# The gates of a mixture-of-experts layer as one product of 512 moving tokens, turned back by small transposes

## The chip, the cores and the metric

The kernel is one program on one core of a Trainium2 chip. The metric is the device time of one execution in microseconds, the median of several; smaller is better. Beside the times there is one execution taken by the hardware profiler, from which all rows below come.

## What is computed

The input is x of 4 x 1024 tokens with 128 channels, all in fp32. Three blocks follow each other, each on a layer norm of x: half of a mixture-of-experts layer, causal attention with 16 heads of width 8 (rotation on half of each head's channels), and half of the same mixture-of-experts layer again. The change touches the mixture-of-experts layer only:

```python
def ffn(x, gate_w, gate_b, expert_w, expert_b):      # x: b, 1024, 128; 8 experts
    gate = einsum('bsd,ed->bse', x, gate_w) + gate_b
    _, idx = top_k(gate, 2)
    counts = zeros(8).at[idx.reshape(-1)].add(1.0)
    expert_out = relu(einsum('bsd,ehd->bseh', x, expert_w) + expert_b)
    return einsum('bseh,e->bsh', expert_out, counts) / idx.size

x = x + 0.5 * ffn(layernorm(x), ...)
x = x + attention(layernorm(x), ...)
x = x + 0.5 * ffn(layernorm(x), ...)
```

The counts of how often each expert was picked are taken over all 4096 tokens, so no expert product can be weighted before the gates of all tokens are there.

## The kernel before

The program is written out by hand, engine by engine, with semaphores. Tokens lie in 32 tiles of 128, four tiles make a chunk of 512, and two chunks a pair: `it` counts the pairs (0 to 3) and `p` the chunk in a pair. Three "fronts" normalize and transpose x: front 0 ahead of the first mixture-of-experts layer, front 1 ahead of attention, front 2 ahead of the last layer. Fronts 0 and 2 hold the gates; they are what changes.

In front 0 or 2, one chunk passes these stations:

- VectorE takes the statistics of a pair (L786 to L796), GpSimd the inverse deviations (L511), VectorE writes the normalized chunk to `xn[p]` (L803, four instructions of 128 columns).
- TensorE transposes its four tiles into a bank of PSUM, `work[p]` (L1045, `transpose_chunk`). Each is one pass: a weight load of the tile's 128 columns and 128 moving columns of the identity.
- ScalarE copies the bank twice: to `xnt[p]`, which the gates read (L661), and with one added to `xnt_all`, which the experts read later (L664). Both are in `copy_transposed`.
- TensorE multiplies (L1053, `gate_products`): for each of the four tiles the 128 tokens are the standing operand and the gates' weights `gw` (128 x 8) move. A product of fp32 runs as two passes, so this is eight passes, each with a weight load of 128 columns and 8 moving columns. The result of a tile is 128 tokens x 8 experts in bank 4, `gate_ps`.

`ffn_front` sets the order on TensorE: the transposes of one chunk always stand ahead of the gates of the chunk before it. After the last gates VectorE adds the biases for all tiles at once (L816), finds the two best experts (L824 to L848), counts them (L852), TensorE sums the counts over partitions (L1081), and VectorE scales the experts' weights (L862). Only then do the expert products start (L1098: 128 passes of 512 moving columns in each layer). In front 0 the two products of L1108 and the weight products of L1075 stand between the gates and L1081 on TensorE.

Front 2 comes in two halves: the pairs 0 and 1, then the output products of attention's last batch (L1221, which wait for data that comes back over DMA and is multiplied by VectorE at L980), then the pairs 2 and 3.

Attention lies between. Its passes on TensorE: L1192 (scores, 50 rows of the array), L1178 (maxima, 48 rows), L1161 (128 rows, 32 columns) and L1210 (values, 128 rows, 32 columns, four of them side by side).

Of the kernel before, what the change touches and what calls it, by code (L numbers as in the profile page):

```python
# [26 lines left out]
ds = bass.ds  # L27

P = 128
B, T, C = 4, 1024, 128  # L30
H, L, DH = 16, 64, 8
DHE = DH // 2
E = 8
# [5 lines left out]
PAIRS = N_TOK // (2 * CH)  # L39
# [121 lines left out]
def atleast(eng, sem, value):  # L161

    if isinstance(value, int) and value <= 0:
        return
    eng.wait_ge(sem, value)


def reached(eng, sem, count):


    eng.wait_ge(sem, count + 1)
# [8 lines left out]
def build(nc, x, wq_t, wk_t, wv_t, q_c, q_e, k_c, k_e, v_up, wc, gate_wt, gate_b, exp_wt, exp_bt,  # L180
          cos, sin, out):
    ctx = ExitStack()
    with ctx:
        def sb(name, shape, dt=F32):
            return ctx.enter_context(nc.sbuf_tensor(name, shape, dt))

        def sem(name):
            return ctx.enter_context(nc.semaphore(name))

        def sem2(name):  # L190
            return [sem(f"{name}{p}") for p in range(2)]
# [3 lines left out]
        bank = [banks[:, i, :] for i in range(8)]  # L195
# [2 lines left out]
        work = bank[5:8]  # L198
        qk_ps = [bank[i][:] for i in (2, 3, 4)]
        gate_ps = bank[4]  # L200
        xnt_ps = bank[0:2]
        v_ps = bank[6:8]
        w_prod_ps = {"q": bank[7][:, 0:CH // 2], "k": bank[7][:, CH // 2:CH], "v": bank[7][:, 0:C]}
# [3 lines left out]
        ident = sb("ident", [P, P])  # L207
# [7 lines left out]
        gw = sb("gw", [P, E])  # L215
# [16 lines left out]
        xnt = [sb(f"xnt{p}", [P, CH]) for p in range(2)]  # L232
# [12 lines left out]
        prob = sb("prob", [P, N_PBUF, CH])  # L245
# [3 lines left out]
        rot_a, rot_b = [prob[:, p, :] for p in range(2)], prob[:, 2, :]  # L249
        rest = [[prob[:, i, :] for i in pair] for pair in ((3, 4), (5, 10))]  # L250
        cos_sb, sin_sb = (prob[:, 2 * i:2 * i + 2, :].rearrange("p a t -> p (a t)") for i in (3, 4))
        den = sb("den", [P, DEN_W])
        rec = sb("rec", [P, DEN_W])
        pmax = sb("pmax", [P, HG, KT, 4])
# [36 lines left out]
        tp_ready = {f: sem2(f"tp_ready_{f}") for f in range(3)}  # L291
        xnt_ready = {f: sem2(f"xnt_ready_{f}") for f in range(3)}
        xnt_saved = {f: sem2(f"xnt_saved_{f}") for f in (0, 2)}
        gates_ready = {f: sem2(f"gates_ready_{f}") for f in (0, 2)}
        cnt_ready = {f: sem(f"cnt_ready_{f}") for f in (0, 2)}
        cnt_sum = {f: sem(f"cnt_sum_{f}") for f in (0, 2)}
# [11 lines left out]
        v_ready = sem2("v_ready")  # L308
# [344 lines left out]
        def _(act):  # L653
# [3 lines left out]
            def copy_transposed(f, it, p):  # L657
                reached(act, tp_ready[f][p], it + 1)

                reached(act, v_ready[p] if f == 1 else gates_ready[f][p], it)  # L660
                nc.scalar.copy(xnt[p][:], xnt_ps[p] if f == 1 else work[p][:]).then_inc(xnt_ready[f][p], 1)  # L661
                if f != 1:

                    nc.scalar.activation(xnt_all[:, it * 2 * CH + p * CH:it * 2 * CH + (p + 1) * CH], work[p][:],  # L664
                                         ACT.Identity, bias=ones[:, 0:1]).then_inc(xnt_saved[f][p], 1)

            def front(f):
                for it in range(0, PAIRS):
                    for p in range(2):
                        copy_transposed(f, it, p)  # L670

            def normalize(n):

# [33 lines left out]
            for side, n in enumerate("qk"):  # L707
                src = w_prod_ps[n].rearrange("p (g m r i d) -> p g m r i d", g=G, m=2, r=2, i=2)
                for kind, (r, d) in enumerate(((0, 0), (0, DHE), (1, DHE))):
                    for m in range(2):  # L710
                        ins = nc.scalar.copy(w_qk[:, kind, side, :, :, :, m], src[:, :, m, r, :, d:d + DHE])
# [3 lines left out]
            chunks = 2 * PAIRS  # L715
            for n in range(chunks - 2):
                normalize(n)
            copy_transposed(1, 0, 0)
            for n in range(chunks):
                if n + 1 < chunks:  # L720
# [45 lines left out]
            for h in range(2):  # L766
                copy_outputs(N_GROUP - 1, (N_GROUP - 1) % N_RING, (N_GROUP - 1) // N_RING, h)

            front(2)


        @block.vector
# [264 lines left out]
        def _(pe):  # L1037
            def transpose_chunk(f, it, p):
                pe.wait_ge(xn_ready[f][p], it + 1)
                reached(pe, xnt_ready[f][p], it)  # L1040
                if f != 1:
                    reached(pe, xnt_saved[f][p], it)
                src, dst = (xn_second[2 * it + p], xnt_ps[p]) if f == 1 else (xn[p], work[p])
                for t in range(TPC):
                    ins = nc.tensor.transpose(dst[:, t * P:(t + 1) * P], src[:, t, :], ident[:])  # L1045
                ins.then_inc(tp_ready[f][p], 1)

            def gate_products(f, it, p):

                reached(pe, xnt_ready[f][p], it + 1)  # L1050
                tile = it * 2 * TPC + p * TPC
                for t in range(TPC):
                    ins = nc.tensor.matmul(gate_ps[:, ds((tile + t) * E, E)], xnt[p][:, t * P:(t + 1) * P], gw[:],  # L1053
                                           start=True, stop=True)
                ins.then_inc(gates_ready[f][p], 1)

            def ffn_front(f, start=0, end=PAIRS):

                transpose_chunk(f, start, 0)
                if end - start > 1:  # L1060
                    for it in range(start, end - 1):
                        transpose_chunk(f, it, 1)
                        gate_products(f, it, 0)
                        transpose_chunk(f, it + 1, 0)
                        gate_products(f, it, 1)
                transpose_chunk(f, end - 1, 1)
                for p in range(2):
                    gate_products(f, end - 1, p)

            def weight_product(n):  # L1070

# [35 lines left out]
            for s in range(2):  # L1107
                nc.tensor.matmul(bank[s][:], ones[:], ews[:, 4 * s:4 * s + 4, :].rearrange("p e c -> p (e c)"),  # L1108
                                 start=True, stop=True).then_inc(spread_sum, 1)
# [207 lines left out]
```

## Time and profile before

| | us |
|---|---|
| median of 3 runs | 655.73 |
| lowest and highest | 654.46, 655.80 |
| the profiled execution's own time | 657.87 |
| its span, first to last instruction | 656.1 |
| TensorE busy | 610.2 (93%) |
| VectorE busy | 539.2 (82%) |
| ScalarE busy | 386.5 (59%) |
| GpSimd busy | 189.2 (29%) |

PE is TensorE's matmuls and PEld its weight loads, DVE is VectorE, ACT ScalarE, POOL GpSimd, SP the engine that issues the DMAs. Lines such as L1053 are lines of the kernel before. A matmul record lasts from its start to the end of its trip through the array, so records of successive passes overlap; what a pass costs in a stream is the step from one start to the next. The granted clock is given as a share of 2.4 GHz: 1.00, or 0.50 which is 1.2 GHz.

### The profile page before, as it was taken

To read this page: it belongs to the slowest core of one execution; us is meant where nothing else is said; L and a number is where in the kernel's file an instruction comes from. 1 tells how busy PE (TensorE), PEld (TensorE's weight loads), DVE (VectorE), ACT (ScalarE), POOL (GpSimd) and SP (SyncE) were. 2 spreads that over 40 slices of the span, in tenths; PEclk is the share of its full clock that TensorE was granted. 3 is DMA by queue.
4 is the path that set the end of the run, shared out by engine and by line. 5 is a ranking of instruction groups with operands and counts; after the bars stand their busy time and mean duration, and the time that the engine had idled before them with its cause. 6 is when DMAs were issued, how large, how long until landed. Compare 5 with 4: busy or idle time off the path is not lost.

```text
span 656.1 us, 14123 instructions
## 1 busy us (share of the span) xinstructions
PE 610.2 (93%) x5352; PEld 302.1 (46%) x5352; DVE 539.2 (82%) x1137; ACT 386.5 (59%) x767; POOL 189.2 (29%) x310
## 2 busy tenths in 40 slices
PE   2999998989999999999999999999999988759995
PEld 1955444643444444444444444444444344654442
DVE  6657987799779999999999999999999346554775
ACT  1400226840569888888988888898888945120000
POOL 4102585970122222222222312222231214100121
PEclk9979999975579999999999999999999978557998
DMA  9200000449202111211211111121110241200111
GB/s 280 53 0 0 1 0 0 124 120 226 62 2 59 51 31 44 59 38 27 58 49 29 47 54 42 29 59 46 26 52 11 69 118 32 65 0 10 39 32 48
DMA packets 28740, 34.40 MB, mean 52 GB/s; under 512 B 9984, under 2 KB 19968, under 8 KB 28672
## 3 DMA queue, kind: packets, MB, share of 16 engines
q1 hardware_dynamic: 28672, 33.50, 18.7%
q8 instruction: 42, 0.69, 0.4%
q14 instruction: 26, 0.21, 0.1%
HBM read 22.11 MB, written 10.75 MB: 50 GB/s over the span
## 4 chain that ended last, share of the span: by engine, by line
PE 79%; DVE 12%; ACT 3%; issue 2%; DMA 2%; SPq 1%; POOL 0%; POOLq 0%; DVEq 0%; ACTq 0%
PE banks L1210 24%; PE banks L1098 18%; PE banks L1192 18%; PE banks L1178 9%; DVE pmax L965 5%; PE banks L1053 4%; PE banks L1174 2%; PE banks L1045 2%; PE banks L1221 2%; DVE prob L952 1%; PE banks L1161 1%; DVE stats L786 1%; DVE prob L950 1%; SPq L426 1%; ACT parts L696 1%
## 5 line engine op out<-in xcount | busy, mean ns | idle before, releaser
L965 DVE TENSOR_REDUCE pmax<-banks 128x1 f32<-128x512 f32 (+2 forms) x576 | 350.7, 682 | 15.2 <-PE banks L1178 14.9
L753 ACT ACTIVATE prob<-banks 128x512 f32<-128x512 f32 x576 | 312.3, 607 | 63.0 <-PE banks L1192 56.5
L1178 PE MATMUL banks<-stack_k,stack_q 48*128 48x128 bf16 (+2 forms) x1280 | 198.2, 275 | 1.2 <-DVE pmax L965 1.2
L1192 PE MATMUL banks<-stack_q,stack_k 50*128 50x512 bf16 (+3 forms) x768 | 193.0, 336 | 0.3 <-DVE pmax L965 0.2
L1210 PE MATMUL banks<-prob,v_st 128*32 128x256 f32 (+2 forms) x2304 | 187.6, 398 | 0.5 <-POOL prob L628 0.5
L628 POOL TENSOR_SCALAR_AFFINE_SELECT prob<-prob 128x512 f32<-128x512 f32 x128 | 79.5, 639 | 217.2 <-ACT prob L753 217.1
L1098 PE MATMUL banks<-ews,xnt_all 128*128 128x512 f32 x256 | 116.4, 618 | 2.5 <-DVE ews L862 2.5
L1192 PEld LDWEIGHTS banks<-stack_q,stack_k 50*128 50x128 bf16 x768 | 57.2, 95 | 133.0 <-ACT prob L753 110.0
L1178 PEld LDWEIGHTS banks<-stack_k,stack_q 48*128 48x128 bf16 x1280 | 88.4, 97 | 22.6 <-DVE pmax L965 13.2
L1098 PEld LDWEIGHTS banks<-ews,xnt_all 128*128 128x128 f32 x256 | 50.6, 199 | 66.0 <-issue 64.6
L905 DVE SCALAR_TENSOR_TENSOR x_sb<-banks,x_sb 128x512 f32<-128x512 f32 x64 | 43.8, 684 | 34.6 <-PE banks L1098 34.6
L1210 PEld LDWEIGHTS banks<-prob,v_st 128*32 128x32 f32 x2304 | 46.0, 109 | 54.4 <-issue 41.0
L552 POOL TENSOR_TENSOR x_sb<-x_sb,acc 128x512 f32<-128x512 f32 x16 | 20.3, 1266 | 122.4 <-DVE acc L905 122.3
L1174 PE MATMUL banks<-mask_k,mask_q 64*128 64x256 bf16 x256 | 52.2, 287 | 0.6 <-DMA stack_k<-parts_dram 0.5
L1045 PE MATMUL banks<-ident,xn 128*128 128x128 f32 x72 | 18.3, 413 | 18.8 <-DVE xn L803 18.8
L905 DVE SCALAR_TENSOR_TENSOR acc<-banks,acc 128x512 f32<-128x512 f32 x48 | 32.7, 681 | 0.0
L615 POOL CAST m_split<-neg_max 128x16 bf16<-128x16 f32 x32 | 6.3, 196 | 89.6 <-DVE neg_max L972 89.6
L661 ACT COPY xnt<-banks 128x512 f32<-128x512 f32 x24 | 13.9, 584 | 27.1 <-PE banks L1045 27.1
L1053 PEld LDWEIGHTS banks<-gw,xnt 128*128 128x128 f32 x128 | 28.8, 332 | 1.6 <-ACT xnt L661 1.5
L1053 PE MATMUL banks<-gw,xnt 128*128 128x8 f32 x128 | 27.6, 348 | 1.1 <-ACT xnt L661 1.1
L1127 PE MATMUL banks<-xnt,w_qk 128*128 128x512 f32 x48 | 22.3, 601 | 2.5 <-DVE prob L946 2.2
L1045 PEld LDWEIGHTS banks<-ident,xn 128*128 128x128 f32 x72 | 13.9, 229 | 20.9 <-issue 12.5
(99 smaller groups left out, 393.9 us busy)
## 6 DMA issues: line engine op xcount, KB each, us to landing
stack_q<-parts_dram SPq DMA_DIRECT2D x32, 96.0 KB
stack_k<-parts_dram SPq DMA_DIRECT2D x32, 96.0 KB
parts_dram<-parts SPq DMA_DIRECT2D x3, 768.0 KB, 6.3
parts_dram<-parts SPq DMA_DIRECT2D x9, 256.0 KB, 6.4
x_sb<-x SPq DMA_DIRECT2D x4, 512.0 KB, 6.1
stack_q<-parts_dram SPq DMA_DIRECT2D x32, 64.0 KB
stack_k<-parts_dram SPq DMA_DIRECT2D x32, 64.0 KB
y_dram<-y_sb SPq DMA_DIRECT2D x64, 32.0 KB
```

Source lines behind the costliest of these rows:

```text
L628: ins = nc.gpsimd.affine_select(out=tiles, in_=tiles, compare_op=ALU.is_ge, fill=0.0, base=0, pattern=[[0, HG], [1, P]], channel_multiplie ...
L753: nc.scalar.activation(prob[:, s % N_PBUF, :], st_ps[index % N_RING][:], ACT.Exp, scale=SCALE).then_inc(exp_done, 1)
L905: nc.vector.scalar_tensor_tensor(out=total, in0=products, scalar=0.0, in1=total, op0=ALU.max, op1=ALU.add).then_inc(exp_used[f][s], 1)
L965: ins = nc.vector.tensor_reduce(pmax[:, j, qt:pieces[-1][0] + 1:step, c:c + 1], work[w][:].rearrange("p (a t) -> p a t", t=tiles * P), AX. ...
L1045: ins = nc.tensor.transpose(dst[:, t * P:(t + 1) * P], src[:, t, :], ident[:])
L1053: ins = nc.tensor.matmul(gate_ps[:, ds((tile + t) * E, E)], xnt[p][:, t * P:(t + 1) * P], gw[:], start=True, stop=True)
L1098: ins = nc.tensor.matmul(bank[4 * s + t][:], xnt_all[:, token:token + P], ews[:, 4 * s:4 * s + 4, :].rearrange("p e c -> p (e c)"), start= ...
L1127: nc.tensor.matmul(qk_ps[i], w_qk[:, i, :, :, :, :, :].rearrange("p s g h d j -> p (s g h d j)"), xnt[p][:], start=True, stop=True).then_i ...
L1174: nc.tensor.matmul(work[w][:].rearrange("p (a s t) -> p s a t", s=2, t=HALF_ROWS)[:, part, :, :], mask_q[own, part, :], mask_k[own, part, ...
L1178: ins = nc.tensor.matmul(work[w][:, col:col + tiles * P], stack_q[r][rows, j // 2, qt * P:(qt + 1) * P], stack_k[r][rows, j // 2, k0 * P:( ...
L1192: ins = nc.tensor.matmul(st_ps[index % N_RING][:, col:col + w], stack_k[r][rows, j // 2, kt * P:(kt + 1) * P], stack_q[r][rows, j // 2, q: ...
L1210: ins = nc.tensor.matmul(y_ps[q // CH][j * HROW:(j + 1) * HROW, q % CH:q % CH + w], v_st[r][:, kt, j, :], prob[:, (HG * b + j) % N_PBUF, c ...
```

## The change

The gates of a chunk are computed with the operands exchanged. `gw` (8 columns) stands and the chunk's 512 tokens move, in one product (two passes), which leaves 8 experts x 512 tokens in a bank of PSUM, `turned_ps[p]` (bank 2 or 7). ScalarE copies these 8 rows to `turned[p]` in SBUF. Four small transposes (8 rows x 128 columns each, against an 8 x 8 identity) bring them back to 128 tokens x 8 experts in `gate_ps`, where everything after reads them as before. The small transposes of a chunk stand two chunks behind its large ones. On ScalarE the new copy of a chunk stands behind the two copies of the next chunk.

```diff
+        turned_ps = [bank[2], bank[7]]
+        turned = [prob[:, 10 + p, :] for p in range(2)]
...
-                reached(act, v_ready[p] if f == 1 else gates_ready[f][p], it)
+                if f == 1:
+                    reached(act, v_ready[p], it)
+                else:
+                    atleast(act, turned_ready[f][p], it)
...
+            def copy_turned(f, it, p):
+                act.wait_ge(turned_ready[f][p], it + 1)
+                reached(act, gates_ready[f][p], it)
+                nc.scalar.copy(turned[p][0:E, :], turned_ps[p][0:E, :]).then_inc(turned_copied[f][p], 1)
+
+            def front(f, start=0, end=PAIRS):
+                for n in range(2 * start, 2 * end):
+                    copy_transposed(f, n // 2, n % 2)
+                    if n > 2 * start:
+                        copy_turned(f, (n - 1) // 2, (n - 1) % 2)
+                copy_turned(f, end - 1, 1)
...
-            front(2)
+            front(2, 0, B - 2)
+            front(2, B - 2, B)
...
             def gate_products(f, it, p):
                 reached(pe, xnt_ready[f][p], it + 1)
+                atleast(pe, turned_copied[f][p], it)
+                nc.tensor.matmul(turned_ps[p][0:E, :], gw[:], xnt[p][:], start=True,
+                                 stop=True).then_inc(turned_ready[f][p], 1)
+
+            def turn_gates(f, it, p):
+                pe.wait_ge(turned_copied[f][p], it + 1)
                 tile = it * 2 * TPC + p * TPC
                 for t in range(TPC):
-                    ins = nc.tensor.matmul(gate_ps[:, ds((tile + t) * E, E)], xnt[p][:, t * P:(t + 1) * P], gw[:],
-                                           start=True, stop=True)
+                    ins = nc.tensor.transpose(gate_ps[:, ds((tile + t) * E, E)], turned[p][0:E, t * P:(t + 1) * P],
+                                              ident[0:E, 0:E])
                 ins.then_inc(gates_ready[f][p], 1)
...
+                chunks = [(n // 2, n % 2) for n in range(2 * start, 2 * end)]
+                for i in range(len(chunks) + 2):
+                    if i < len(chunks):
+                        transpose_chunk(f, *chunks[i])
+                    if 0 < i <= len(chunks):
+                        gate_products(f, *chunks[i - 1])
+                    if i > 1:
+                        turn_gates(f, *chunks[i - 2])
```

TensorE at the start of front 0, before: four transposes of a chunk (L1045), then the four products (L1053, 128 x 8 each) of the chunk before it.

```order
L1045 MATMUL banks<-ident,xn0 128x128 x4
L1045 MATMUL banks<-ident,xn1 128x128 x4
L1053 MATMUL banks<-gw,xnt0 128x8 x4
L1045 MATMUL banks<-ident,xn0 128x128 x4
L1053 MATMUL banks<-gw,xnt1 128x8 x4
L1045 MATMUL banks<-ident,xn1 128x128 x4
```

The same place after (L1061 is the old L1045, L1068 the new product, L1075 the small transposes out of `turned`, which lies in `prob`):

```order
L1061 MATMUL banks<-ident,xn0 128x128 x4
L1061 MATMUL banks<-ident,xn1 128x128 x4
L1068 MATMUL banks<-xnt0,gw 8x512
L1061 MATMUL banks<-ident,xn0 128x128 x4
L1068 MATMUL banks<-xnt1,gw 8x512
L1075 MATMUL banks<-ident,prob 128x8 x4
L1061 MATMUL banks<-ident,xn1 128x128 x4
L1068 MATMUL banks<-xnt0,gw 8x512
L1075 MATMUL banks<-ident,prob 128x8 x4
```

Four products of 8 moving columns became one of 512, and behind it stand four small transposes of the chunk before that.

ScalarE at the same place, before, and then after (L678 is the new copy; L669 and L672 are the old L661 and L664):

```order
L661 COPY xnt<-banks 128x512 [waits gates_ready_01,tp_ready_01]
L664 ACTIVATE xnt_all<-banks,ones 128x512
L661 COPY xnt<-banks 128x512 [waits gates_ready_00,tp_ready_00]
L664 ACTIVATE xnt_all<-banks,ones 128x512
```

```order
L669 COPY xnt<-banks 128x512 [waits tp_ready_01]
L672 ACTIVATE xnt_all<-banks,ones 128x512
L678 COPY prob<-banks 8x512 [waits gates_ready_00,turned_ready_0_0]
L669 COPY xnt<-banks 128x512 [waits turned_ready_0_0,tp_ready_00]
L672 ACTIVATE xnt_all<-banks,ones 128x512
L678 COPY prob<-banks 8x512 [waits gates_ready_01,turned_ready_0_1]
```

From the second chunk on ScalarE has three instructions per chunk in place of two, and the third waits for TensorE's product of the chunk before.

## Rows read from the trace of the kernel before

**Rows 1.** Page: TensorE's busy share and granted clock (tenths) in 40 slices.

```profile
PE   2999998989999999999999999999999988759995
...
PEclk9979999975579999999999999999999978557998
```

**Rows 2.** Chain that ended last, front 0: start us, us, what held the end.

```profile
16.95 0.95 PE banks L1045 x4
17.91 1.51 PE banks L1053 x8
...
30.17 3.23 PE banks L1053 x16
...
33.49 0.44 DVE gates L816
...
39.44 0.62 DVE counts L852
```

**Rows 3.** The same chain, the ends of front 2's halves.

```profile
560.86 3.21 PE banks L1053 x16
564.07 3.76 PE banks L1221 x16
...
579.63 3.23 PE banks L1053 x16
```

**Rows 4.** Timeline: start us, us, engine, line, out<-in, shapes, count [idle before].

```profile
16.80 1.10 PE L1045 MATMUL banks<-ident,xn 128*128 128x128 f32 x4
17.49 1.83 PEld L1053 LDWEIGHTS banks<-gw,xnt 128*128 128x128 f32 x8
...
17.94 0.59 ACT L661 COPY xnt<-banks 128x512 f32<-128x512 f32 x1 [1.26 <-PE banks L1045]
18.42 0.69 ACT L664 ACTIVATE xnt_all<-banks,ones 128x512 f32<-128x512 f32 x1
...
45.15 0.34 PEld L1098 LDWEIGHTS banks<-ews,xnt_all 128*128 128x128 f32 x1 [0.52 <-issue]
46.00 0.34 PEld L1098 LDWEIGHTS banks<-ews,xnt_all 128*128 128x128 f32 x1 [0.52 <-issue]
...
59.03 0.19 PEld L1098 LDWEIGHTS banks<-ews,xnt_all 128*128 128x128 f32 x1 [0.24 <-issue]
59.46 0.19 PEld L1098 LDWEIGHTS banks<-ews,xnt_all 128*128 128x128 f32 x1 [0.24 <-issue]
```

**Rows 5.** Line L1053: durations in ns, min/median/max, of loads and matmuls.

```profile
L1053 PEld LDWEIGHTS banks<-gw,xnt x128: 287/333/338, 15.1 to 582.4; 128*128 128x128 f32 x128
L1053 PE MATMUL banks<-gw,xnt x128: 218/361/381, 15.1 to 582.5; 128*128 128x8 f32 x128
```

**Rows 6.** Timeline of attention, where passes of other array shapes follow each other.

```profile
175.25 0.29 PE L1161 MATMUL banks<-ident_bf,m_split 128*32 128x128 bf16 x1
...
175.47 0.60 PE L1192 MATMUL banks<-stack_q,stack_k 50*128 50x512 bf16 x1
175.47 0.61 PE L1178 MATMUL banks<-stack_k,stack_q 48*128 48x128 bf16 x4
```

**Rows 7.** Windows: us; busy (count) of PE, PEld, DVE, ACT, POOL; granted clock; DMA.

```profile
28.00:32.00 4.00, 4.00 (x21) 4.00 (x21) 0.87 (x4) 2.29 (x5) 0.00 (x0) 1.00 0.03 6
...
576.00:580.00 4.00, 4.00 (x22) 4.00 (x21) 0.00 (x0) 1.51 (x3) 0.00 (x0) 0.50 0.00 0
...
165.00:188.00 23.00, 22.85 (x163) 8.88 (x161) 16.40 (x27) 12.90 (x24) 3.84 (x8) 0.50 0.11 37
188.00:211.00 23.00, 22.97 (x295) 10.33 (x291) 22.09 (x38) 20.53 (x41) 6.10 (x13) 1.00 0.16 43
```

**Rows 8.** Timeline of front 2, its first gates, and between its halves.

```profile
555.26 1.73 PE L1053 MATMUL banks<-gw,xnt 128*128 128x8 f32 x8
...
563.29 0.69 DVE L980 TENSOR_TENSOR y_sb<-y_sb,acc 128x512 f32<-128x512 f32 x1 [5.03 <-DMA acc<-rec_dram]
564.03 3.49 PEld L1221 LDWEIGHTS banks<-wc_sb,y_sb 128*128 128x128 f32 x16
```

More of the change, by code:

```diff
@@ L293, in build @@
         xnt_saved = {f: sem2(f"xnt_saved_{f}") for f in (0, 2)}
+        turned_ready = {f: sem2(f"turned_ready_{f}_") for f in (0, 2)}
+        turned_copied = {f: sem2(f"turned_copied_{f}_") for f in (0, 2)}
         gates_ready = {f: sem2(f"gates_ready_{f}") for f in (0, 2)}
@@ L665, in copy_transposed @@
                                          ACT.Identity, bias=ones[:, 0:1]).then_inc(xnt_saved[f][p], 1)
[L667 to L670, printed above, removed]
+            def copy_turned(f, it, p):
[8 more added lines that the diff above has]
+                copy_turned(f, end - 1, 1)
             def normalize(n):
@@ L1050, in gate_products @@
                 reached(pe, xnt_ready[f][p], it + 1)
+                atleast(pe, turned_copied[f][p], it)
[3 more added lines that the diff above has]
+                pe.wait_ge(turned_copied[f][p], it + 1)
                 tile = it * 2 * TPC + p * TPC
                 for t in range(TPC):
-                    ins = nc.tensor.matmul(gate_ps[:, ds((tile + t) * E, E)], xnt[p][:, t * P:(t + 1) * P], gw[:],
-                                           start=True, stop=True)
+                    ins = nc.tensor.transpose(gate_ps[:, ds((tile + t) * E, E)], turned[p][0:E, t * P:(t + 1) * P],
+                                              ident[0:E, 0:E])
                 ins.then_inc(gates_ready[f][p], 1)
             def ffn_front(f, start=0, end=PAIRS):
[L1059 to L1068, printed above, removed]
+                chunks = [(n // 2, n % 2) for n in range(2 * start, 2 * end)]
[6 more added lines that the diff above has]
+                        turn_gates(f, *chunks[i - 2])
             def weight_product(n):
```

## The prediction

> **What bounds the kernel now.** I read the page's slices first: TensorE is busy at nine tenths nearly throughout, but its granted clock dips in three places [rows 1], and the last of them covers front 2. Next the chain that ended last. In front 0 it runs through TensorE alone from the first transposes to the last gates: per chunk 0.95 us of L1045 and 1.51 us of L1053, 2.46 us together, until L1053 ends at 33.40 and VectorE's gates start at 33.49 [rows 2]. In both halves of front 2 it does the same, and the first half hands straight to L1221 at 564.07 [rows 3]. So in both fronts every microsecond that TensorE takes more or less moves the end, and the twelve passes of a chunk are what counts.
>
> At which clock do they run? In front 2 the windows grant 0.50, which is 1.2 GHz. In front 0 the same column reads 1.00 [rows 7], but the durations deny it: the eight loads of L1053 step by (1.83 - 0.33) / 7 = 0.214 us [rows 4, 5], twenty-one to twenty-two passes fill 4 us there as in front 2 [rows 7], and 16 passes of L1053 hold the chain for 3.23 us in either [rows 2, 3]. I take both fronts as running at the low level. All this happens with TensorE booked 4.00 of 4.00 us, so full records alone do not lift the clock here.
>
> **The change part by part, at the low level, per chunk.**
>
> Large transposes: unchanged, four steps of (1.10 - 0.46) / 3, about 0.213 us, so 0.85 us, with 0.46 us for the last record's own length; the steps equal those of the loads [rows 4].
>
> Removed: eight passes of L1053, 8 x 0.214 = 1.71 us by themselves, 1.51 us as the chain books them because one step is shared with the transposes [rows 2]. They cost a weight load each, not their 8 columns.
>
> Added, the product: two passes of 512 moving fp32 columns. The nearest rows are the expert passes, which step by 46.00 - 45.15 = 0.85 us at the low level and by 0.43 us at the high one [rows 4]. Two are 1.71 us. Its own load is 8 columns wide and can lie under the pass before it: nothing. So the product alone costs as much as all eight passes that it replaces. With 8 of 128 columns standing a pass might be cheaper in principle; L1210's four-side-by-side passes are not, so I leave it.
>
> Added, the small transposes: four passes, each with a load of 128 columns over 8 rows. By L1053's loads (same columns, same type) 4 x 0.214 = 0.85 us. The ends: if a load of 8 rows were half as dear, 0.43 us; if load and matmul didn't overlap, 4 x 0.361 = 1.44 us by the matmul's record [rows 5]. I take 0.85, since the steps of L1053 show the same pattern of a long load and a short matmul. The Trainium skill ("TensorE: Matmul & The Clock Gate", LDWEIGHTS) says that a load's time goes by its columns and not by its rows. No run here shows a load of 8 rows; by that rule 0.85 stands and the lower end falls away.
>
> Added, the handovers. Each chunk now changes the shape of the array three times: 128 x 128 for the large transposes, 128 rows x 8 columns for the product, 8 rows for the small ones. Attention shows what such a change costs at the low level: L1161 (128 rows x 32 columns, 128 bf16 columns moving) starts at 175.25, L1192 (50 rows) at 175.47. The pass itself takes about 0.10 us, as the steps of L1178 show ((0.61 - 0.31) / 3); 0.11 us is left [rows 6]. Front 0 gets 19 such changes, the halves of front 2 seven and nine. The lower end is 0. The upper end adds a load of 128 columns that can no longer hide under the pass before it, about 0.13 us in each of 16 chunks, 2.1 us. I take 0.11. The Trainium skill ("TensorEngine Tiling (Array Packing)", Key Properties) states that changing the tiling mode drains TensorE, which speaks against this change; the row above agrees in kind, and without the drain the sum would be that of the second case below.
>
> Added, ScalarE's copy: one COPY of 512 columns, by L661 0.59 us [rows 4]. ScalarE spends 0.59 + 0.69 us per chunk now and would spend under 1.9 us, while TensorE's chunk takes more than three. Behind its wait for the product stand the next chunk's two copies, which cannot start before the next large transposes are done anyway, and these come on TensorE after that product. So it hides, and TensorE finds `turned` ready. Only at a front's end does TensorE see it: the last small transposes wait about 0.6 us from the last product, of which those of the chunk before (0.85 us) cover all. DMAs are not touched.
>
> The sum, counting what TensorE has to issue from the first common moment on:
>
> - Front 0, from the third chunk's transposes at 16.80: 6 x 0.85 + 7 x 1.71 + 8 x 0.85 = 23.9 us, ending at 40.7 where it now ends at 33.4: +7.3. With 19 changes x 0.11: +9.4.
> - Front 2, first half. TensorE frees L1221 at 564.03, and VectorE's L980 is done at 563.29 + 0.69 = 563.98 [rows 8]. These two tie now, so nothing covers a later front. The first product can start where the first gates do now, at 555.26 [rows 8], and ends at 557.0. After it come 2 large sets, 3 products and 4 small sets, 10.2 us; with two tenths for the normalized data that the third chunk waits for, that is 567.5 against 564.07 [rows 3]: +3.5. With 7 changes: +4.3.
> - Front 2, second half, now ending at 582.86 [rows 3]: the same passes, +3.6; with 9 changes: +4.6.
>
> Together 7.3 + 3.5 + 3.6 = 14.4 us without the changes of shape, 18.3 us with them. VectorE's chain from gates to counts (33.49 to 40.06) only moves, in both layers, and the experts behind it [rows 2]. The profiled execution would go from 657.87 to 676.2; the median of the runs stands 2.1 us lower, and from 655.73 it becomes **674.0 us**.
>
> **The rivals.**
>
> *Second case: low clock, handovers free.* 655.73 + 14.4 = 670.1 us. It holds if a load of the next shape runs while the last pass streams. The row of L1161 speaks against it.
>
> *Third case: low clock, and the turning back dearer.* If the small transposes cost their whole 0.36 us each, the sum grows by 16 x 0.59 = 9.4 us: 683 us. With only the exposed loads it is 676.
>
> *Fourth case, the other side: the clock rises in the fronts.* The old front hardly streams: 8 moving columns against a load of 128. The new one streams 512 columns for half of its time. Attention shows both levels under full records: 0.50 from 165 to 188 with 22.85 of 23 us booked, then 1.00 with the same mix [rows 7]. If the product's passes wake the clock, a chunk costs 0.43 + 0.86 + 0.43 + 0.33 = 2.05 us at the high level against 2.46 now. Each front first pays its low stretch, because front 2's halves both start after waits and front 0 at the program's start. With the rise one chunk into front 0, at 20.5, 5 large sets, 6 products, 7 small sets and 16 changes of shape are left: 5 x 0.43 + 6 x 0.86 + 7 x 0.43 + 16 x 0.11 = 12.1 us. It ends at 32.6, 0.8 us sooner, or 2.6 us sooner with free handovers. Each half of front 2 has two dear chunks (+1.3 each) ahead of two cheap ones: +0.5 and +0.9, and L1221 gives back 1 to 1.7 us. The sum lies between -5 and +4, about 0: 651 to 660 us. It is faster only if the rise comes by the second product in front 0 and within the first half of front 2. Against it: 23 us of booked attention passes at 0.50, streams of 512 columns among them, did not lift it [rows 7], and the new product uses 8 of 128 columns of the array. The Trainium skill ("TensorE: Matmul & The Clock Gate", the HAM clock gate) says that the half clock is the default and that activity releases it. Taken for this product, it is this fourth case; front 0's full records at 0.214 us per pass don't bear it out for short passes.
>
> That the change would not do what it says is not likely: the rows of the order show the new passes where they are meant to be.
>
> **How the numbers follow.** Low clock with paid handovers 0.52 (674.0), low clock with free ones 0.22 (670.1), dearer turning 0.08 (676 to 683), the rise 0.18 (651 to 660). Later work falls at other moments of the clock's changes, above all the low stretch of attention's start and the experts' first passes (0.85 us instead of 0.43 per pass), which I put at 2 us either way. The range that leaves out no more than two tenths is 660 to 681 us. A measurement of this kernel can tell about 0.2% from no change, that is 1.3 us. Only the fourth case reaches there: faster 0.08, within 0.2% 0.06, slower 0.86.
>
> **What would show it.** In the chain of the changed kernel, front 0 should end near 42.8 us, not 33.4; the product's passes should start 0.85 us apart, the small transposes' loads 0.21 us apart, and between product and small transposes about 0.11 us should be left over. L1221 should start near 568.3 plus front 0's delay of 9.4. ScalarE should never end a wait of the small transposes except at a front's end. It would be wrong if the product's passes start 0.43 us apart (fourth case), or if small transposes step well under 0.2 us at 0.50 of the clock.

## The result: the clock rose in the fronts, and the kernel became faster

The changed kernel takes 648.3 us (median of 5 runs, 647.74 to 651.41), the kernel before 655.58 us in the same comparison. The ratio is 0.9915, 95% interval 0.9889 to 0.9941. I had forecast 674.0 us and slower. Timed twice more on other occasions the ratio was 0.9934 (0.9908 to 0.9960) and 0.9926 (0.9901 to 0.9951): the gain is about 0.7 to 0.8%, near 5 us.

The profiled execution took 648.27 us, its span is 646.5 us. The clock in the page's slices, against [rows 1]:

```profile
PEclk9979999985699999999999999999999988978999
```

The dip that covered front 2 is mostly gone, and the one at attention's start is shallower. The chain that ended last, in front 0 (columns as in [rows 2]; L1061 is the old L1045, L1068 the new product, L1075 the small transposes, L832 the old L816):

```profile
15.08 1.88 PE banks L1068 x2
16.96 1.05 PE banks L1061 x4
18.00 1.81 PE banks L1068 x2
19.81 0.40 PE banks L1075 x4
20.21 0.59 PE banks L1061 x4
20.80 0.96 PE banks L1068 x2
21.75 0.34 PE banks L1075 x4
22.09 0.59 PE banks L1061 x4
...
30.60 0.58 ACT prob L678
31.19 0.04 issue
31.23 0.42 PE banks L1075 x4
...
31.75 0.44 DVE gates L832
...
37.70 0.61 DVE counts L868
```

Two products cost 1.88 and 1.81 us, the later ones 0.95 to 0.97 us: the same passes in about half the time. From 20 us on a chunk costs 22.09 - 20.21 = 1.88 us (large transposes 0.59, product 0.96, small transposes 0.34) where it cost 2.46 [rows 2], and VectorE's gates start at 31.75 instead of 33.49. At the end of the front TensorE waits for ScalarE's last copy, which the forecast had covered at the low clock.

Front 2, its windows (columns as in [rows 7]), first half and second half:

```profile
545.80:549.00 3.20, 3.12 (x10) 1.53 (x10) 1.54 (x8) 1.97 (x4) 2.03 (x2) 0.50 0.16 21
549.00:555.80 6.80, 6.00 (x31) 2.40 (x30) 1.81 (x8) 4.67 (x9) 0.00 (x0) 1.00 0.59 150
564.00:569.40 5.40, 5.22 (x15) 2.35 (x16) 3.29 (x13) 3.00 (x6) 0.68 (x1) 0.50 0.00 0
569.50:574.60 5.10, 4.72 (x26) 1.90 (x24) 0.00 (x0) 3.60 (x7) 0.00 (x0) 1.00 0.00 0
```

In this profile each half starts at 0.50 (TensorE had waited 1.74 and 4.75 us for VectorE just before) and reaches 1.00 some 3 and 5 us after its first transposes. Between the halves, where TensorE and VectorE tied before [rows 8]:

```profile
555.30 0.41 PE L1075 MATMUL banks<-ident,prob 8*128 8x8 f32 x4 [0.33 <-ACT prob L678]
556.13 0.69 DVE L996 TENSOR_TENSOR y_sb<-y_sb,acc 128x512 f32<-128x512 f32 x1 [5.32 <-DMA acc<-rec_dram]
556.88 0.97 PEld L1241 LDWEIGHTS banks<-wc_sb,y_sb 128*128 128x128 f32 x8 [1.26 <-DVE y_sb L996]
```

The first half ends 1.2 us too soon to be of use: the data of the DMA comes last now. Its gain arrives another way, as the output products (L1241, the old L1221) run at the high level, 0.97 us for 8 loads against 3.49 for 16. The other 8 follow at 558.27, and all are loaded 2.4 us after the first one starts.

Where the 9.6 us between the two spans went, stage by stage, from the starts in the two timelines (before, after):

| stage | before | after | difference |
|---|---|---|---|
| start to front 0's gates on VectorE | 33.49 | 31.75 | -1.7 |
| those gates to the first expert pass | 8.96 | 8.96 | 0 |
| first expert pass to the first transposes of front 1 | 59.50 | 58.33 | -1.2 |
| front 1 and the maxima, to attention's first exponential | 64.59 | 66.07 | +1.5 |
| attention's first group | 29.78 | 24.63 | -5.2 |
| groups 2 to 15 | 322.20 | 322.12 | -0.1 |
| last group, to front 2's first transposes | 34.80 | 34.02 | -0.8 |
| front 2, to its gates on VectorE | 29.63 | 28.78 | -0.9 |
| those gates to the end | 73.1 | 71.8 | -1.3 |

The largest single item lies in attention, which the change does not touch. So the first question for the experiments was how much of all this belongs to the change.

### The profile page after: what moved, and what is told of

Same layout as the page of the kernel before. It is cut to its first block, busy times and chain, and to the rows that moved or that the text cites. A ratio compares the mean times of both kernels' runs of the same rounds, so it can differ in the third digit from the quotient of the medians.

```text
span 646.5 us, 14100 instructions
## 1 busy us (share of the span) xinstructions
PE 594.3 (92%) x5320; PEld 273.5 (42%) x5320; DVE 538.6 (83%) x1137; ACT 394.5 (61%) x783; POOL 190.3 (29%) x310
## 4 chain that ended last, share of the span: by engine, by line
PE 77%; SPq 7%; DVE 6%; DMA 4%; ACT 2%; issue 2%; POOL 1%; POOLq 0%; DVEq 0%; ACTq 0%
PE banks L1230 24%; PE banks L1212 18%; PE banks L1118 18%; PE banks L1198 9%; SPq L398 3%; SPq L407 2%; PE banks L1194 2%; PE banks L1068 2%; PE banks L1061 1%; DMA acc<-rec_dram 1%; PE banks L1241 1%; PE banks L1181 1%; DVE pmax L981 1%; DVE stats L802 1%; DMA den<-y_sb 1%
## 5 line engine op out<-in xcount | busy, mean ns | idle before, releaser
L1198 PE MATMUL banks<-stack_k,stack_q 48*128 48x128 bf16 (+2 forms) x1280 | 195.4, 272 | 1.4 <-DVE pmax L981 1.4
L1212 PE MATMUL banks<-stack_q,stack_k 50*128 50x512 bf16 (+3 forms) x768 | 190.4, 332 | 0.9 <-DMA stack_q<-m_parts 0.7
L1230 PE MATMUL banks<-prob,v_st 128*32 128x256 f32 (+2 forms) x2304 | 184.9, 393 | 0.5 <-POOL prob L633 0.5
L1118 PE MATMUL banks<-ews,xnt_all 128*128 128x512 f32 x256 | 113.9, 607 | 2.8 <-DVE ews L878 2.8
L1061 PE MATMUL banks<-ident,xn 128*128 128x128 f32 x72 | 14.8, 350 | 18.8 <-DVE xn L819 18.8
L692 ACT ACTIVATE y_sb<-x_sb,shift,rstd 128x128 f32<-128x128 f32 x24 | 9.9, 483 | 22.8 <-POOL shift L568 22.8
L669 ACT COPY xnt<-banks 128x512 f32<-128x512 f32 x24 | 13.9, 585 | 15.8 <-PE banks L1061 15.8
L601 POOL TENSOR_TENSOR parts<-prob,parts 128x512 bf16<-128x512 f32 x16 | 21.3, 1352 | 0.9 <-ACT parts L716 0.6
L516 POOL TENSOR_TENSOR rstd<-var_eps,neg_half 128x8 f32<-128x8 f32 x8 | 13.9, 1755 | 25.6 <-DVE var_eps L810 25.6
```

The costliest lines, as they stand in the source:

```text
L601: nc.gpsimd.tensor_tensor(whole[:, 2, s, chunk_cols[p]], rest[p][s], whole[:, 1, s, chunk_cols[p]], ALU.subtract).then_inc(lo_ready, 1)
L1118: ins = nc.tensor.matmul(bank[4 * s + t][:], xnt_all[:, token:token + P], ews[:, 4 * s:4 * s + 4, :].rearrange("p e c -> p (e c)"), start= ...
L1198: ins = nc.tensor.matmul(work[w][:, col:col + tiles * P], stack_q[r][rows, j // 2, qt * P:(qt + 1) * P], stack_k[r][rows, j // 2, k0 * P:( ...
L1212: ins = nc.tensor.matmul(st_ps[index % N_RING][:, col:col + w], stack_k[r][rows, j // 2, kt * P:(kt + 1) * P], stack_q[r][rows, j // 2, q: ...
L1230: ins = nc.tensor.matmul(y_ps[q // CH][j * HROW:(j + 1) * HROW, q % CH:q % CH + w], v_st[r][:, kt, j, :], prob[:, (HG * b + j) % N_PBUF, c ...
```

## The experiments

The theory after the result (P): the product's passes of 512 moving columns lift TensorE's clock in the front they stand in; the rest of the difference is where the clock's changes happen to fall in one execution. The rivals: the short first group belongs to the change (Q); the clock rose because the old passes went, or by the small transposes (R).

**The kernel before, profiled again.** No edit.

> The unchanged kernel, profiled a second time. Theory P: the moments at which TensorE's clock changes are not tied to the kernel's work, so the low stretch at attention's start (140.1 to 187.8 us, 47.8 us long in the first profile) has another length here, 34 to 48 us, and attention's first group takes between 24 and 30 us instead of 29.8. Rival Q: the stretch is tied to the work and comes out the same, 47.8 us within one, and the first group 29.8 us. Time 655.6 either way, ratio 1.000.

Measured: 654.32 us, ratio 0.9993 (0.9966 to 1.0020). Attention's first group took 26.65 us instead of 29.78 with the same program. What differed from the first profile are the weight products behind front 0 and, after them, the start of the experts:

```profile
36.79 3.46 PE L1075 MATMUL banks<-up_q,prob 128*128 128x32 f32 x16
40.06 3.60 PE L1075 MATMUL banks<-up_k,prob 128*128 128x32 f32 x16
43.48 0.57 PE L1081 MATMUL banks<-counts,ones 128*128 128x8 f32 x2
45.20 4.56 PE L1098 MATMUL banks<-ews,xnt_all 128*128 128x512 f32 x5 [1.15 <-DVE ews L862]
```

In the first profile of before the same 32 passes took about 2.3 and 1.95 us:

```profile
36.79 2.29 PE L1075 MATMUL banks<-up_q,prob 128*128 128x32 f32 x16
38.91 1.95 PE L1075 MATMUL banks<-up_k,prob 128*128 128x32 f32 x16
```

In the second profile the clock stayed low, the counts' product waited behind them, and the experts started at 45.20 instead of 42.45. So the kernel before has a loss of 2.75 us that comes and goes, and the 29.78 us of the first profile were the long end of what this kernel's first group takes. That speaks against Q, but does not settle it.

**The new gates in one front only.** The functions of both kernels stand side by side; `NEW` is (0,) in the first run and (2,) in the second.

```diff
+                if f not in NEW:
+                    tile = it * 2 * TPC + p * TPC
+                    for t in range(TPC):
+                        ins = nc.tensor.matmul(gate_ps[:, ds((tile + t) * E, E)], xnt[p][:, t * P:(t + 1) * P], gw[:],
+                                               start=True, stop=True)
+                    ins.then_inc(gates_ready[f][p], 1)
+                    return
...
```

> The new gates in front 0 only, the old ones in front 2. Theory P (the product's passes lift the clock in the front they are in): front 0 ends near 31.7 instead of 33.4 us, the clock rises in it near 20 us, the experts' first slow passes get fewer; front 2 keeps 0.50 and 8.9 us per half as before. Time 655.6 - 1.7 - 0 to 1.7 for the experts' start = 652 to 654. Rival Q (what happens in front 0 also shortens the low stretch at attention's start): 648 to 650, with a first group near 24.6 us.

> The new gates in front 2 only, the old ones in front 0. Theory P: front 0 ends at 33.4 us as before; front 2 rises to 1.00 within each half, L1241's passes (output products) run at the high level; between the halves 1.2 us less, the experts' first slow passes between 0 and 1.7 us less. Time 655.6 - 1.5 to 3 = 652.6 to 654. Rival Q: attention's first group also gets shorter here, then 648 to 650.

Front 0 alone: 652.56 us, ratio 0.9963 (0.9944 to 0.9982). The gates start at 31.59, and the weight products run at the high level, so that the experts start at 40.54:

```profile
33.23 1.87 PE L1104 MATMUL banks<-up_q,prob 128*128 128x32 f32 x16
...
40.54 8.88 PE L1127 MATMUL banks<-ews,xnt_all 128*128 128x512 f32 x13 [1.74 <-DVE ews L880]
```

Against 42.45 and 45.20 in the two profiles of before that is 1.9 or 4.7 us. The time is inside the forecast of P, and the first group, 26.4 us, is not the 24.6 that Q asked for. What P missed here is the experts' first passes, which did not get cheaper: the expert passes took 59.4 us from first to last start, before's 59.1 and 58.5.

Front 2 alone: 656.28 us, ratio 1.0005 (0.998 to 1.003), no change that can be measured. P had forecast 652.6 to 654, so this forecast missed. The first group was 26.8 us, not shorter, as P has it. Front 2 itself took 29.16 us, against 29.63 and 29.61 in before's two profiles (L1077 the product, L1250 the output products):

```profile
553.59 1.02 PE L1077 MATMUL banks<-xnt,gw 128*8 128x512 f32 x2
...
564.63 1.98 PE L1250 MATMUL banks<-wc_sb,y_sb 128*128 128x128 f32 x8 [1.55 <-DVE y_sb L998]
...
573.43 1.79 PE L1077 MATMUL banks<-xnt,gw 128*8 128x512 f32 x2
```

Here the first half ran at the high level from its first product on, although TensorE had waited 1.74 us just before it as well. But what it won was lost again: the second eight output products waited 1.55 us for data that came late over DMA, and the second half began 19.4 us after front 2's first transposes, where before has 19.2. The second half had one dear product and took 9.8 us from its first transposes to VectorE's gates instead of 10.4. In the first profile of the changed kernel it was the other way about: the second half began after 18.3 us and then took 10.5. So front 2 wins 0.5 to 0.9 us in these profiles, too little for the timed runs to show.

Front 0 is the part that is worth something by itself. The full change measures 0.9915 to 0.9934, more than the two parts together (0.9963 x 1.0005 = 0.9968). The first of its three intervals, 0.9889 to 0.9941, lies below that of front 0 alone, 0.9944 to 0.9982, and the two later ones overlap it. Whether front 2 adds more once front 0 is changed as well stays open.

**The old gates, with an idle product ahead of them.**

```diff
+                nc.tensor.matmul(warm_ps[p][0:E, :], gw[:], xnt[p][:], start=True, stop=True)
                 tile = it * 2 * TPC + p * TPC
                 for t in range(TPC):
                     ins = nc.tensor.matmul(gate_ps[:, ds((tile + t) * E, E)], xnt[p][:, t * P:(t + 1) * P], gw[:],
```

> The old gates stay, with their eight passes per chunk, and the new product of 512 moving columns is added ahead of them with a result that nobody reads; nothing is turned back and ScalarE has no third copy. Theory P (passes of 512 moving columns lift the clock even with 8 columns standing): the clock rises in the fronts, a chunk costs about 0.44 + 0.86 + 0.87 = 2.2 us at the high level against 2.45, the time is 650 to 657. Rival R (what lifted the clock was the going of the old passes, or the small transposes): the clock stays low in the fronts, a chunk costs 4.1 us, and 16 chunks x 1.7 make it 680 us.

Measured: 665.26 us (659.87 to 680.03), ratio 1.0133 (1.0087 to 1.0179). The passes in front 0 (L1052 the idle product, L1055 the old gates, L1046 the transposes):

```profile
21.40 1.88 PE L1055 MATMUL banks<-gw,xnt 128*128 128x8 f32 x8
23.13 1.09 PE L1046 MATMUL banks<-ident,xn 128*128 128x128 f32 x4
24.16 1.88 PE L1052 MATMUL banks<-xnt,gw 128*8 128x512 f32 x2
25.96 1.11 PE L1055 MATMUL banks<-gw,xnt 128*128 128x8 f32 x8
26.93 0.64 PE L1046 MATMUL banks<-ident,xn 128*128 128x128 f32 x4
27.50 1.03 PE L1052 MATMUL banks<-xnt,gw 128*8 128x512 f32 x2
...
29.37 0.63 PE L1046 MATMUL banks<-ident,xn 128*128 128x128 f32 x4
```

The clock rises in this front too, near 26 us, with the old passes all in place: 1.88 us becomes 1.03 and 1.11. So it needs neither the going of the old passes nor the small transposes, and R as it was put, a clock that stays low and 680 us, is out. But the product's passes do not always suffice. They lift the clock later than in the changed kernel, and in the second half of front 2 not at all (columns as in [rows 7]):

```profile
574.00:580.00 6.00, 6.00 (x21) 3.35 (x20) 2.36 (x9) 2.26 (x5) 0.00 (x0) 0.50 0.00 0
580.00:590.00 10.00, 10.00 (x27) 4.57 (x25) 0.00 (x0) 2.32 (x4) 0.00 (x0) 0.50 0.00 0
```

My 650 to 657 us missed as well. A chunk costs 25.96 - 21.40 = 4.56 us at the low level and 29.37 - 26.93 = 2.44 at the high one, where I had expected 2.2 and before's chunk costs 2.46. There was nothing to win at the high level and 2.1 us per chunk to lose at the low one: front 0 ended 5.4 us later than before's and front 2 took 7.3 us longer. That the short passes beside the long ones hold the clock back is a likely reading of the second half, and not shown: the moments of the clock's changes move by themselves, and this is one profile.

**The changed kernel again**, and once more beside the candidates below.

> The changed kernel again, timed in more runs. Theory P: its gain over before is front 0's 1.8 us, about 2.7 us in those executions in which before runs the weight products behind front 0 at the low level, 1 us in front 2 and at most 1 to 2 us where the experts start; attention's first group (24.6 us in the first profile, 29.8 in before's) is chance and comes out anywhere from 24.6 to 30. Then the ratio is 0.992 to 0.996. Rival Q: the short first group belongs to the change; it is 24.6 us again and the ratio stays 0.989 to 0.992.

> The changed kernel a third time, on the same chip as the three runs below. Theory P: the ratio to before lies with the two measured so far, 0.9915 and 0.9934, so 0.990 to 0.995, and attention's first group takes anything between 24.6 and 30 us (24.6 and 26.2 in the two profiles so far, against 29.8 and 26.7 in before's). Rival Q (a short first group belongs to the change): below 26 us again.

Measured: 651.56 us, ratio 0.9934 (0.9908 to 0.9960), and 650.36 us, 0.9926 (0.9901 to 0.9951), both ratios within P's. The first groups were 26.23 and 25.61 us: the first is not the 24.6 of Q, the second is below 26 as Q had it. The first of these two profiles has one set of small transposes at 0.50, which prices what the forecast could only bound. The second row is a set at 1.00 from the changed kernel's first profile:

```profile
555.06 0.50 PEld L1075 LDWEIGHTS banks<-ident,prob 8*128 8x128 f32 x4 [1.70 <-issue]
```

```profile
554.56 0.32 PEld L1075 LDWEIGHTS banks<-ident,prob 8*128 8x128 f32 x4 [0.86 <-ACT prob L678]
```

In the first row the loads start 0.107 us apart from the second on, in the second row (0.32 - 0.14) / 3 = 0.06 us.

**The small transposes as plain products**, first with 8 rows, then with everything padded to 128 x 128.

```diff
-                    ins = nc.tensor.transpose(gate_ps[:, ds((tile + t) * E, E)], turned[p][0:E, t * P:(t + 1) * P],
-                                              ident[0:E, 0:E])
+                    ins = nc.tensor.matmul(gate_ps[:, ds((tile + t) * E, E)], turned[p][0:E, t * P:(t + 1) * P],
+                                           ident[0:E, 0:E], start=True, stop=True)
```

```diff
...
-                nc.tensor.matmul(turned_ps[p][0:E, :], gw[:], xnt[p][:], start=True,
+                nc.tensor.matmul(turned_ps[p][:, :], gw_wide[:], xnt[p][:], start=True,
...
+                    ins = nc.tensor.matmul(gate_ps[:, ds((tile + t) * E, E)], turned[p][:, t * P:(t + 1) * P],
+                                           ident[:, 0:E], start=True, stop=True)
```

> The changed kernel, with the small transposes written as plain fp32 products of the same operands (8 rows x 128 columns standing, the 8 x 8 identity moving), so two passes each in place of one. In the changed kernel the small transposes step by 0.06 us at the high clock, where a product's load of 128 rows steps by 0.11. Theory M (a load for a transpose is the cheap one, whatever its rows): these passes step by 0.11 us, eight cost 0.86. Rival N (a load of 8 rows is cheap): they step by 0.06, eight cost 0.49. The chunk grows from 1.88 us to 2.5 (M) or 2.1 (N).

> As the run before it, and the gates' weights stand padded with zeros to 128 columns, so that all of the product, the copy and the turning work on 128 rows and 128 columns and no pass changes the array's shape. Handovers paid (my sum's 0.11 us each): the gap between the product's last pass and the next load, 0.09 us in the changed kernel, and the 0.15 us between large transposes and product are gone, a chunk is 0.3 us shorter than its passes plus handovers, near 0.43 + 0.86 + 0.86 = 2.15 us. Handovers free in the other kernel too: no difference to e6 beyond the loads.

With 8 rows (a single execution, 667.37 us):

```profile
22.07 1.05 PE L1075 MATMUL banks<-ident,prob 8*128 8x8 f32 x8
23.05 0.66 PE L1061 MATMUL banks<-ident,xn 128*128 128x128 f32 x4
23.64 1.02 PE L1068 MATMUL banks<-xnt,gw 128*8 128x512 f32 x2
24.59 1.05 PE L1075 MATMUL banks<-ident,prob 8*128 8x8 f32 x8
25.57 0.66 PE L1061 MATMUL banks<-ident,xn 128*128 128x128 f32 x4
...
566.43 1.88 PE L1068 MATMUL banks<-xnt,gw 128*8 128x512 f32 x2
```

With one shape (a single execution, 655.33 us; L1067, L1074 and L1081 are its transposes, product and turning):

```profile
25.25 0.63 PE L1067 MATMUL banks<-ident,xn 128*128 128x128 f32 x4
25.71 1.02 PE L1074 MATMUL banks<-xnt,gw_wide 128*128 128x512 f32 x2
26.57 0.95 PE L1081 MATMUL banks<-ident,prob 128*128 128x8 f32 x8
27.39 0.64 PE L1067 MATMUL banks<-ident,xn 128*128 128x128 f32 x4
```

A plain pass with 8 rows steps by (1.05 - 0.25) / 7 = 0.11 us, with 0.25 us for the last record's own length. One with 128 rows steps by the same 0.11 (the records of L1081). So the 0.06 us of the changed kernel is the price of a transpose's load, not of few rows (M holds, N falls). The rule of the Trainium skill ("TensorE: Matmul & The Clock Gate", LDWEIGHTS) is that rows don't count, and this step agrees. The chunk is 25.57 - 23.05 = 2.52 us with three changes of shape and 27.39 - 25.25 = 2.14 us without any: 0.38 us for three, 0.13 each, at the high level. At single places: product to turning 0.95 against 0.86, large transposes to product 0.59 against 0.46. The handovers are real. The Trainium skill ("TensorEngine Tiling (Array Packing)", Key Properties) states that a change of the tiling mode drains TensorE, and the 0.13 us agree in kind.

The last row of the run with 8 rows shows something else. In the first half of its front 2 the products still cost 1.88 us at 566.43, some 13 us after the half's first transposes, with eight short passes beside them in every chunk; front 2 took 39.9 us. With one shape they cost 1.02 us in that half from the first one on. Like the second half under the idle product above, this says that two long passes per chunk do not always lift the clock. What decides it stays open, with one profile of each.

**Idle passes where attention starts.**

```diff
                 maxima_unit(k // N_UNIT, k % N_UNIT)
+                idle_pass(0)
```

> The changed kernel, and one pass of 512 moving bf16 columns with a result that nobody reads behind each of the maxima's units ahead of attention's first group, where VectorE sets the pace (0.60 us per unit) and the clock is low. Theory P (the low clock there costs the first group 1.5 to 6.7 us): the clock stays at 1.00 through the prologue, the first group takes 23.1 us, and the time falls by 1.5 to 4 us against the changed kernel: 645 to 649. Rival: the passes come on top of a low clock, a unit takes 0.85 us and the prologue grows by up to 10 us.

The executions fell apart: 651.89 and 652.21 us, and four between 674 and 677 us. The profile is of the first kind. In it the prologue (the maxima ahead of the first group) runs at 1.00, where the changed kernel has 0.50, and the first group takes 24.12 us, where P had 23.1:

```profile
140.00:165.00 25.00, 25.00 (x135) 10.09 (x134) 23.66 (x38) 0.51 (x2) 1.00 (x5) 1.00 0.79 197
```

Even so the two short executions are no faster than the changed kernel, and P's 645 to 649 missed: the stretch from front 1 to the first exponential grew from 66.07 us (64.9 in another profile of the changed kernel) to 69.73. What made the four long ones I don't know; no profile shows one, and it stays open.

**Idle passes ahead of the experts, and ScalarE's table early.** The first edit fills TensorE's wait in VectorE's chain (its four idle passes among the weight products are not shown):

```diff
+                for k in range(13 if f == 2 else 0):
+                    pe.wait_ge(dve, 17 + k)
+                    idle_pass(5)
                 pe.wait_ge(cnt_ready[f], 1)
...
+                for k in range(3):
+                    idle_pass(5)
```

The second moves one cast, and with it the load of the function table:

```diff
+            nc.scalar.copy(ident_bf[:], ident[:]).then_inc(ident_cast, 1)
             front(0)
-            nc.scalar.copy(ident_bf[:], ident[:]).then_inc(ident_cast, 1)
```

> The changed kernel, with single passes of 512 moving bf16 columns whose results nobody reads: four among the weight products behind front 0, one behind each step of VectorE's chain between front 2's last gates and its counts, and three between the counts' product and the first expert product. Theory P (the slow first passes of the experts cost half of the low stretch that they fall in, 1.5 us in the first layer and 1.8 to 3.2 us in the second): the experts of both layers run at 0.43 us per pass from the first one on, their length falls from 57.9 and 56.4 to 57.6 us to about 56.4 and 54.8, and the time by 2.5 to 4 us against the changed kernel. Rival (single spaced passes don't hold the clock): no gain, within 1 us, or a loss where idle passes at the low level delay the counts' product.

> The changed kernel with ScalarE's small cast of the identity moved ahead of its front, so that the load of its function table (1.28 us, on the chain at 13.15 us between the first transposes and the first copy) is done while ScalarE is idle. Expected: the first product starts at 13.8 in place of 15.1 us; whether front 0 ends sooner depends on VectorE, which normalizes the third chunk only at 15.6 to 16.7 us and now sets the start of the third chunk's transposes at 16.9. If VectorE sets it, front 0 gains nothing from the earlier product but the product of the second chunk can run ahead: 0 to 0.6 us; if the table load was what counted, 1.3 us.

> The two edits before this one together, as a candidate that beats both kernels. Theory P: their gains add, 2.5 to 4.5 us against the changed kernel, a ratio to before of 0.984 to 0.989. Rival: as the changed kernel, 0.992.

Measured: 647.88 us, 0.9907 (0.9874 to 0.9940); 650.00 us, 0.9942 (0.9915 to 0.9969); both together 648.44 us, 0.9896 (0.9876 to 0.9916), beside the changed kernel's 650.36 us and 0.9926. The first of them is 2.5 us below it, the lower end of P's 2.5 to 4. The profile of the first of them had a first group of 29.76 us and a span of 651.3 us, with the gates of front 0 as in the changed kernel. So the change does not make the group short, and Q as it was put is out: the low stretch there is as long as before's, 47.8 us:

```profile
175.00:180.00 5.00, 5.00 (x37) 1.65 (x33) 2.85 (x5) 2.20 (x5) 0.66 (x2) 0.50 0.01 2
180.00:185.00 5.00, 5.00 (x44) 1.97 (x40) 2.79 (x5) 2.53 (x5) 1.47 (x3) 0.50 0.00 0
```

The same stretch in the first profile of the changed kernel:

```profile
175.00:180.00 5.00, 5.00 (x71) 2.32 (x66) 4.54 (x9) 4.31 (x9) 1.06 (x3) 1.00 0.01 2
180.00:185.00 5.00, 4.92 (x63) 2.15 (x60) 4.96 (x10) 4.29 (x10) 1.92 (x6) 1.00 0.00 2
```

A weaker Q, that the change makes a short group more likely, is not excluded: the three profiles with the old front 0 and no idle product had 29.8, 26.7 and 26.8 us, those with the new one and no idle passes in attention 24.6 to 29.8. Against a large effect of this kind speaks front 0 alone: it won 2.5 us in all, and its experts' earlier start already accounts for 1.9 or more.

The idle passes do what they are for in the second layer: its expert passes take 54.61 us from first to last start in both profiles that have them, and 56.36 to 57.62 us in the changed kernel's three. In the first layer they don't: 59.37 and 58.09 us, and the clock still falls near 40 us there. In both profiles front 2 took 29.9 us, 1.1 more than in the changed kernel's first profile, which takes part of it back. The early table gives nothing by itself: its third chunk waits 1.02 us for VectorE. The two together have the lowest ratio, just outside P's 0.984 to 0.989, though the idle passes alone have the lower median. The intervals of both overlap the changed kernel's, so only their gain over before is certain.

## Why the prediction was wrong

**The clock, which decided it.** The step that failed is "at the low level, per chunk": I priced the new chunk at the clock of the old one and gave the case that "the clock rises in the fronts" 0.18. The argument against it, that the product "uses 8 of 128 columns of the array" and that attention's full records at 0.50 had not lifted the clock, did not hold. In every profile of a kernel with the new gates in front 0 the passes there double their speed near 17 to 21 us, and near 25 with the padded ones. There a chunk costs 1.88 us, where my sum had 3.41 and the handovers. The idle product lifts the clock in front 0 without the rest of the change, so its passes are the cause there; that they need not suffice, the second half of front 2 showed. The trace of before had a hint for it that I passed over: behind the old front 0 stand four passes of 512 columns (L1108), and the second set of weight products after them steps by 0.11 us (38.91 1.95 above) instead of 0.21.

**The fourth case was also priced too high.** It gave 651 to 660 us, the median is 648.3. Its chunk was 2.05 us and measured 1.88; front 0 was to end at 32.6 and ended at 31.65. The rise came near 20 us, where this case had 20.5. It left out what comes behind the front: the weight products find the high clock, which saves up to 2.75 us in those executions in which before doesn't. For front 2 with its output products it came to about nothing, where 0.5 to 1.1 us were won over the profiles of the changed kernel and of front 2 alone.

**Small transposes: mis-sized by two.** 0.85 us at the low level; measured 4 x 0.107 = 0.43 us there, and 4 x 0.06 at the high one. I took the step of a product's load. The large transposes beside it could not show a transpose's own, as each streams 128 columns, which take 0.21 us. The lower end of my bounds was the right value, by luck: I had put it down to few rows, and given it up rightly as far as rows go, while it is the transpose that halves the load.

**Handovers: right.** 0.11 us forecast at the low level, 0.13 us measured at the high one, three per chunk.

**The product: right at either level.** 0.85 us per pass at 0.50, 0.43 at 1.00.

**ScalarE's copy: right in the stream, wrong at the ends.** It never held a chunk inside a front. At each front's end TensorE idles 0.33 us for the last copy, because at the high clock the small transposes of 0.34 us no longer cover its 0.57.

**Where the halves of front 2 meet: right.** No slack was there; once TensorE came sooner the DMA was late next. In the first profile 1.2 us of idle stands ahead of L1241, in the third 1.0 us and in that of front 2 alone 1.55 us, both ahead of the second eight passes.

**The spread.** Two microseconds "either way" for attention's start and the experts' first passes was too little: the first group alone took 24.6 to 29.8 us over profiles of kernels that are the same there, and the weight products add 0 or 2.75 us.

## What to carry to other kernels

Ask at which clock each stretch runs, by the step of a known pass and not by the clock column alone, before pricing an edit on TensorE. An edit that is dearer at equal clock can win by replacing short passes behind long weight loads with long streams. And before a difference is credited to a change, profile the old kernel twice: 5.2 of the 9.6 us between the first pair here lay in one group of attention that both kernels share, and whose length went from 24.6 to 29.8 us over profiles in which its code was the same.

## What the runs showed of the hardware

- Two fp32 passes of 512 moving columns per chunk, with only 8 of 128 columns standing, took TensorE from 1.2 to 2.4 GHz in front 0 in every profile that has them. Beside eight short passes they did not always: in the second half of front 2 under the idle product the granted clock was 0.50 from 574 to 590 us. Attention's passes stayed at 0.50 for 34 to 48 us.
- A transpose's load of 128 fp32 columns steps by 0.06 us at 2.4 GHz and 0.107 us at 1.2 GHz, a plain product's by 0.11 and 0.21; at 2.4 GHz the latter holds with 8 rows as with 128.
- A change of the array's shape costs about 0.13 us at 2.4 GHz.
- Up to the first change that the trace records, the clock column reads 1.00 whatever the passes show: so for front 0 of the kernel before, whose loads step by 0.214 us [rows 4, 7].
